# The activation scales of an int8 product: spread by TensorE, or through memory

## What was changed

A tile's scales (all tiles but the last) are stored by ScalarE as 128 floats of a row of a DRAM tensor, right after the tile's turning transfer. At the head of ScalarE's turn for the next batch, one DMA reads both rows of a batch back, broadcast to all 128 partitions, into `as_s`. In the last batch the first tile's row is read alone and the last tile keeps the transpose and the copy. TensorE's waits for `as_copied` go, and VectorE waits for the read (`as_in`).

```diff
--- before.py
+++ after.py
@@ -173,6 +173,7 @@
         mag_ready, mag1_ready, scale_ready, inv_ready = sem("mag_ready"), sem("mag1_ready"), sem("scale_ready"), sem("inv_ready")
         quant_ready, abf_ready = sem("quant_ready"), sem("abf_ready")
         a_turned, bc_done, as_copied = sem("a_turned"), sem("bc_done"), sem("as_copied")
+        scale_stored, as_in = sem("scale_stored"), sem("as_in")
         w8_done, scaled_ready, out_ready = sem("w8_done"), sem("scaled_ready"), sem("out_ready")
 
         def wait_from(engine, semaphore, count):
@@ -214,6 +215,9 @@
         g_upd = lambda b, c: pG[(5 * b + 1 + c) % 2]
 
         acc_use = lambda b, m: 4 * b + m
+
+
+        scales = nc.dram_tensor("scales", (NB, 2 * P), F32, kind="Internal").ap()
 
         block = ctx.enter_context(nc.Block())
 
@@ -459,11 +463,21 @@
                 wait_from(act, y_done, 4 * (b - 1))
                 nc.scalar.copy(ht[:, b % 2, :], pH[:, 0:2 * P]).then_inc(h_cast, 1)
 
-            def copy_scale(t):
+            def store_scale(t):
                 b, j = divmod(t, 2)
-                act.wait_ge(bc_done, t + 1)
+                act.wait_ge(scale_ready, t + 1)
+                act.dma_start(scales[b:b + 1, j * P:(j + 1) * P].rearrange("o n -> n o"), a_scale[:, t:t + 1]).then_inc(scale_stored, 16)
+
+            def spread_scales(b, tiles):
+                act.wait_ge(scale_stored, 16 * (2 * b + tiles))
                 wait_from(act, scaled_ready, 4 * (b - 1))
-                nc.scalar.copy(as_s[:, b % 2, j, :], pH[:, 2 * P:3 * P]).then_inc(as_copied, 1)
+                act.dma_start(as_s[:, b % 2, 0:tiles, :], scales[b:b + 1, 0:tiles * P].rearrange("o (j n) -> o j n", j=tiles
+                              ).to_broadcast([P, tiles, P])).then_inc(as_in, 16)
+
+            def copy_last_scale():
+                act.wait_ge(bc_done, 1)
+                wait_from(act, scaled_ready, 4 * (LAST - 1))
+                nc.scalar.copy(as_s[:, LAST % 2, 1, :], pH[:, 2 * P:3 * P]).then_inc(as_copied, 1)
 
             def turn_a(t):
                 b, j = divmod(t, 2)
@@ -531,17 +545,18 @@
             mask_weights(2)
             integer_of(0)
             turn_a(0)
-            copy_scale(0)
+            store_scale(0)
             integer_of(1)
             turn_a(1)
+            store_scale(1)
             for b in range(1, NB):
                 t = 2 * b
-                copy_scale(t - 1)
+                spread_scales(b - 1, 2)
                 if b < LAST:
                     read_even(b + 1)
                 integer_of(t)
                 turn_a(t)
-                copy_scale(t)
+                store_scale(t)
                 if b < LAST:
                     factor_of_c(b + 1)
                     high_of_c(b + 1)
@@ -549,9 +564,13 @@
                         mask_weights(b + 2)
                     cast_h(b + 1)
                     high_of_batch(b + 1)
+                if b == LAST:
+                    spread_scales(b, 1)
                 integer_of(t + 1)
                 turn_a(t + 1)
-            copy_scale(NT - 1)
+                if b < LAST:
+                    store_scale(t + 1)
+            copy_last_scale()
 
         @block.vector
         def _(dve):
@@ -742,7 +761,7 @@
             def scale_out(b, mp):
                 dve.wait_ge(w8_done, 4 * b + mp + 1)
                 wait_from(dve, out_ready, 4 * b + mp - 1)
-                dve.wait_ge(as_copied, 2 * b + 2)
+                dve.wait_ge(as_in, 16 * (b + 1))
                 if b == 0:
                     dve.wait_ge(kept_in, 16)
                 for m2 in range(2):
@@ -802,10 +821,10 @@
                                                           as_s[:, LAST % 2, j, :], ALU.mult, ALU.mult)
                 last.then_inc(scaled_ready, 1)
 
-            dve.wait_ge(as_copied, NT - 1)
+            dve.wait_ge(as_in, 16 * NB)
             for mp in range(4):
                 scale_tail(0, mp, (pG[0], pG[1], acc[0], acc[1])[mp], 0)
-            dve.wait_ge(as_copied, NT)
+            dve.wait_ge(as_copied, 1)
             for mp in range(4):
                 scale_tail(1, mp, (pY[0], pY[1], pG[0], pG[1])[mp], 0)
 
@@ -934,8 +953,6 @@
             def lora_a(b):
 
                 pe.wait_ge(c_made, b + 1)
-                if b >= 2:
-                    pe.wait_ge(as_copied, 2 * b - 1)
                 wait_from(pe, ht_ready, b)
                 if b == 0:
                     pe.wait_ge(q_ready, 2)
@@ -988,11 +1005,10 @@
                 nc.tensor.matmul(y_bank(t, half)[:, :], ht[:, b % 2, j * P:(j + 1) * P], lora_r[:, half * HALF:(half + 1) * HALF],
                                  start=False, stop=True).then_inc(y_done, 1)
 
-            def spread_scale(t):
-                pe.wait_ge(scale_ready, t + 1)
-                wait_from(pe, as_copied, t)
-                pe.wait_ge(ht_ready, max(2, (t + 1) // 2 + 1) if t + 1 < NT else NB)
-                nc.tensor.transpose(pH[:, 2 * P:3 * P], a_scale[:, t:t + 1].to_broadcast([P, P]), ident[:, :]).then_inc(bc_done, 1)
+            def turn_last_scale():
+                pe.wait_ge(scale_ready, NT)
+                pe.wait_ge(ht_ready, NB)
+                nc.tensor.transpose(pH[:, 2 * P:3 * P], a_scale[:, NT - 1:NT].to_broadcast([P, P]), ident[:, :]).then_inc(bc_done, 1)
 
             def by_w8(b, mp):
                 n = acc_use(b, mp)
@@ -1102,15 +1118,7 @@
             for b in range(1, NB):
                 t = 2 * b
                 bank_free(t, 0)
-                product(t, 0, range(0, 2))
-                if b == 1:
-                    spread_scale(0)
-                product(t, 0, range(2, 4))
-                if b > 1:
-                    spread_scale(t - 1)
-                product(t, 0, range(4, KC))
-                if b == 1:
-                    spread_scale(t - 1)
+                product(t, 0, range(KC))
                 lora_b(t, 0)
                 bank_free(t, 1)
                 product(t, 1, range(KC))
@@ -1120,9 +1128,7 @@
                 by_w8(b - 1, 0)
                 by_w8(b - 1, 1)
                 bank_free(t + 1, 0)
-                product(t + 1, 0, range(0, 2))
-                spread_scale(t)
-                product(t + 1, 0, range(2, 4))
+                product(t + 1, 0, range(0, 4))
                 if b < LAST:
                     low_rank(b + 1)
                     mixing(b + 1)
@@ -1160,7 +1166,7 @@
             pe.wait_ge(scaled_ready, 4 * LAST)
             by_w8_tail(0, 2, acc[0])
             by_w8_tail(0, 3, acc[1])
-            spread_scale(NT - 1)
+            turn_last_scale()
             pe.wait_ge(quant_ready, 2 * NT)
             pe.wait_ge(a_turned, 16 * NT)
             by_w8_tail(1, 0, pY[0])
```

## The computation

```python
y = x @ base_weight.T + base_bias + lora_B(lora_A(x))       # x: after the first layer
mag = max(abs(y), axis=-1)                                   # one number per token
a_s = where(mag == 0, 1.0, mag / 127)
a = clip(round(y / a_s), -128, 127).astype(int8)
acc = a.astype(int32) @ weight.T
x = x + acc * a_s * weight_scale                             # a_s per token, weight_scale per feature
```

## The kernel as it stood

| | |
|---|---|
| profiled execution | 333.07 us, span 331.3 us |
| granted TensorE clock, mean of the span | 0.992 |
| PE busy | 318.3 us (96%) |
| DVE busy | 144.0 us (43%) |
| ACT busy | 75.9 us (23%) |
| POOL busy | 92.0 us (28%) |
| chain that ended last | PE 87%, DVE 3%, SPq 3%, DMA 2% |
| scale transposes, L995 | x16, 271 ns each (median), 82.4 to 322.8 us |
| copies of the scale, ACT L466 | x16, 265 ns each; 37.1 us idle before 15 of them, for PE pH L995 |
| turning transfer of a tile, ACTq L472 | x16, 3.1 us to landing (median; longest 5.0) |

### Its profile

How to read it: one execution, slowest core, us unless ns; L and a number is a source line. 1 busy time by engine, 2 the same in 40 slices (tenths; PEclk the granted TensorE clock), 3 DMA queues, 4 the chain that set the end, 5 groups by cost and what they waited for, 6 DMA issues and landing times.

```text
span 331.3 us, 5297 instructions
## 1 busy us (share of the span) xinstructions
PE 318.3 (96%) x2063; PEld 259.5 (78%) x2063; DVE 144.0 (43%) x322; ACT 75.9 (23%) x160; POOL 92.0 (28%) x84
## 2 busy tenths in 40 slices
PE   6879989999999999999999999999999999999994
PEld 6357677778888888888888878887888888888894
DVE  6041479845251725164324424361527051815064
ACT  2112288223121301131112203130213021401010
POOL 3043000623030531135032703170308130622045
PEclk9979999999999999999999999999999999999998
DMA  7999982192413232513132423233323411031224
GB/s 234 353 352 404 385 248 49 46 342 60 70 34 127 49 115 57 148 33 113 63 116 57 109 87 95 65 79 127 76 85 64 144 32 65 24 97 22 73 34 190
DMA packets 32112, 40.76 MB, mean 123 GB/s; under 512 B 18886, under 2 KB 19142, under 8 KB 31961
## 3 DMA queue, kind: packets, MB, share of 16 engines
q1 hardware_dynamic: 14920, 33.88, 31.1%
q10 hardware_dynamic: 17024, 4.46, 7.6%
q0 software_dynamic: 144, 2.10, 1.7%
HBM read 23.85 MB, written 8.39 MB: 97 GB/s over the span
## 4 chain that ended last, share of the span: by engine, by line
PE 87%; DVE 3%; SPq 3%; DMA 2%; issue 1%; POOL 1%; ACT 1%; POOLq 0%; DVEq 0%
PE pY L953 16%; PE pY L955 16%; PE pY L954 15%; PE acc L1010 15%; DMA a_rows<-in_A_dram 2%; PE pY L964 2%; PE pY L988 2%; PE pG L930 2%; PE pG L931 2%; PE pY L855 1%; PE acc L822 1%; PE acc L953 1%; PE pG L822 1%; PE acc L954 1%; PE acc L955 1%
## 5 line engine op out<-in xcount | busy, mean ns | idle before, releaser
L953 PE MATMUL pY<-wb_hi,x1h 128*128 128x512 f32 x224 | 91.2, 407 | 0.0
L955 PE MATMUL pY<-wb_hi,x1h 128*128 128x512 f32 x224 | 87.7, 392 | 0.0
L954 PE MATMUL pY<-wb_lo,x1h 128*128 128x512 f32 x224 | 87.4, 390 | 0.0
L352 POOL TENSOR_TENSOR x1h<-xr,x1h 128x512 fp32r<-128x512 f32 x30 | 39.6, 1340 | 105.1 <-ACT x1h L450 105.1
L359 POOL TENSOR_TENSOR xr<-scaled,xr 128x512 f32<-128x512 f32 x28 | 35.7, 1288 | 103.5 <-DVE scaled L750 103.5
L727 DVE TENSOR_REDUCE mag<-pY 128x1 f32<-128x512 f32 x30 | 20.6, 689 | 78.3 <-PE pY L988 78.3
L1010 PE MATMUL acc<-a_t,w_t 128*128 128x256 bf16 x448 | 51.3, 273 | 0.0
L955 PEld LDWEIGHTS pY<-wb_hi,x1h 128*128 128x128 f32 x224 | 42.0, 188 | 9.4
L953 PEld LDWEIGHTS pY<-wb_hi,x1h 128*128 128x128 f32 x224 | 42.1, 188 | 9.2
L1010 PEld LDWEIGHTS acc<-a_t,w_t 128*128 128x128 bf16 x448 | 42.7, 98 | 8.0 <-issue 3.3
L954 PEld LDWEIGHTS pY<-wb_lo,x1h 128*128 128x128 f32 x224 | 42.3, 189 | 7.2
(11 more groups left out here) (173 smaller groups left out, 314.8 us busy)
## 6 DMA issues: line engine op xcount, KB each, us to landing
xr<-in_x_dram SPq DMA_DIRECT2D x16, 512.0 KB, 4.1
out_dram<-xr SPq DMA_DIRECT2D x15, 512.0 KB, 3.1
w_t<-in_W_dram SPq DMA_DIRECT2D x8, 512.0 KB, 9.8
wb_raw<-in_Wb_dram SPq DMA_DIRECT2D x8, 512.0 KB, 12.9
xst<-in_x_dram SPq DMA_DIRECT2D x6, 512.0 KB, 11.0
w_t<-in_W_dram POOLq DMA_DIRECT2D x1, 2048.0 KB, 9.0
lora_r<-b SPq DMA_DIRECT2D x24, 64.0 KB, 2.5
r<-ub SPq DMA_DIRECT2D x21, 64.0 KB, 2.4
```

The source lines that it names most:

```text
L352: nc.gpsimd.tensor_tensor(x1h[:, t % 3, ks, 1, :], xr[(t // 2) % 3][:, t % 2, ks, :], x1h[:, t % 3, ks, 0, :].bitcast(F32), ALU.subtract). ...
L953: nc.tensor.matmul(y_bank(t, half)[:, :], hi, wb_hi[:, k, cols], start=(k == 0), stop=False)
L954: nc.tensor.matmul(y_bank(t, half)[:, :], hi, wb_lo[:, k, cols], start=False, stop=False)
L955: nc.tensor.matmul(y_bank(t, half)[:, :], lo, wb_hi[:, k, cols], start=False, stop=False)
```

## Measured

Slower: a run takes 13.7% more time than it did.

| | before | after |
|---|---|---|
| time, us (median of 4 runs each) | 333.81 (332.88 to 334.49) | 382.47 (378.13 to 384.43) |
| profiled execution, us | 333.07 | 378.13 |
| its span, us | 331.3 | 376.3 |
| mean granted clock | 0.992 | 0.943 |
| PE busy, us | 318.3 | 329.3 |

The ratio is 1.137, with a 95% interval of 1.132 to 1.142. It is taken without two of the four runs of after (384.11 and 384.43 us), which lie over 1.5% above the fastest.

The account below looks back on a forecast made before the run. TensorE's gapless matmul stream was taken as the bound: 333.42 us less 1.8 us for fifteen transposes, with nothing given back, sums to 331.6 us. The forecast was 331.7 us, range 330.8 to 333.2 us.

Parts of the forecast that it names:

- TensorE's gain: In TensorE's matmul stream: fifteen of sixteen scale transposes go, 15 x 0.12 = 1.8 us off the path that sets the end.
- 0.12 us per removed transpose: In TensorE's steady stream: two places take 0.46 us, with a transpose between 0.58 us; not its record's 0.27 us.
- nothing given back: At the head of a batch: the added stores and reads were expected to cost none of the 1.8 us gained.
- Small transfers here land in 2.4 us: Scale's store behind ScalarE's turn: 2.4 us landing, with the turn's 3.1 us ahead; store in about 225, read about 228.
- That leaves about 6 us on either, so I expect nothing given back: Head of a batch: read in at about 228; ScalarE's next work starts at 232.16, VectorE needs the scales at 234.19.
- The adverse case: Store and read each land in about 10 us, scales 7 us late for VectorE, half reaching TensorE in seven batches: 356 us.
- a chance of 0.07 for slower: Whole kernel: slower by over 0.5% got 0.07, within 0.5% 0.43, faster by over 0.5% 0.50.

## Looking back

### Why the prediction was wrong

**The cause of the loss.** The change stores a tile's 128 scales as four-byte pieces, side by side in one run of 512 bytes of memory. Such a store lands in 7.9 us (median), and the result's 512 KB store, issued 1.4 to 1.5 us after it by SyncE, lands only behind it: in the five batches where a load that TensorE needs soon hangs on it, in 6.9 to 11.6 us instead of 3.1 us. The load of the next x waits for that landing, and TensorE for the load (28.8 us in all). With the stores alone added to the kernel before, it took 372.9 us against 334.1 us, 1.113 times as long; the whole change takes 1.137 times. With the change's reads but without its stores it took 333.7 us. With the same slow stores, but those of the odd tiles in these five batches issued 10.6 us later, when the load of x was in, it took 333.9 us against 333.6 us.

**TensorE's gain: right in size, but not all of it reached the end.** The prediction read 0.12 us per removed transpose out of the spacing of the matmuls. In the change without its stores a batch takes TensorE 34.41 us instead of 34.68 us, 0.135 us for each of its two transposes, and from the first int8 product to the last, with 13 transposes between them, 220.66 us instead of 222.44 us. The whole kernel showed little of these 1.8 us (333.7 against 334.1 us, ratio 0.998, interval 0.996 to 1.000). One part is seen in the tail: the last tile's turning transfer landed 4.7 us after its issue instead of 3.3 us, which kept TensorE waiting 1.1 us. The changed kernel has the same (4.8 us, a wait of 1.2 us), and in the five kernels that have stores but no reads it landed in 3.0 to 3.3 us; so it was seen only where the reads are, and why was not tried. So "nothing given back" missed here too. The rest is within the interval. (In the profiled execution the setup was 1.8 us longer as well, but the same setup step starts anywhere from 42.40 to 45.60 us in the eight traces, so nothing follows from it.)

**The landing of the store: the term that was mis-sized.** "Small transfers here land in 2.4 us" took the figure of 64 KB transfers from one part of SBUF to another for a store of 128 four-byte pieces to memory. It measured 7.9 us. The same pieces 512 or 64 bytes apart landed in 2.0 us, and 128 pieces of 512 bytes each, side by side, also in 2.0 us. So what is slow is four-byte pieces packed against each other.

**"That leaves about 6 us on either, so I expect nothing given back": the step that failed.** The check was too narrow. It asked when ScalarE and VectorE would miss the new transfers, and there it was about right even with a landing of 7.9 us: VectorE waited for the read back once, 1.4 us. It did not ask what else is in flight beside them. SyncE's store of the result was issued 1.5 us after the place of the new store, and its landing releases the load of x, which had 1.2 us to spare. That chain was to be read from the profile before: result's store at 222.99, load of x at 226.13 and landed at 230.24, TensorE's first use at 231.44. Any delay of a completion there beyond 1.2 us goes to TensorE.

**The adverse case: right condition, wrong path.** It supposed that the store and its read land in about 10 us each, that VectorE waits for them and that half of this reaches TensorE: 356 us. The slow store came (7.9 us; the read took 5.1 us); the loss came through the result's store and was larger, 382.5 us. With a chance of 0.07 for slower it was held far too unlikely, since no row measured a store of that shape.

**The sum of the loss.** The span grew by 45.0 us. From the first int8 product to the last but the tail it is 260.1 us instead of 222.4 us, 37.6 us more: TensorE's idle time grew by 28.8 us in this part (5 waits for x), and its busy time by 9.0 us, although it had less to do, because the granted clock fell around each gap: in the first one TensorE stood from 133.4 to 139.5 us, and the clock was 0.50 of full speed, the 1.2 GHz level, from 135.4 to 145.7 us. Another 6.2 us come ahead of this part, from one load of `lora_r` that was in flight beside the first tile's store and took 8.8 us to land (TensorE idle 4.7 us, then at the lower clock), and 1.2 us in the tail.

```profile
PEld pG L841 <- DMA xr<-in_x_dram: 30.9, 5, 7.8
PE pG L841 <- DMA xr<-in_x_dram: 28.8, 5, 7.4
...
PE pY L1005 <- DMA lora_r<-b: 4.7, 1, 4.7
...
DVE scaled L769 <- DMA as_s<-scales: 1.4, 1, 1.4
```

These are waits of the kernel after, us in total, times, longest: the first three are on TensorE, the last is all that VectorE lost to the read.

**What stays open.** The stores alone give 1.113, the change 1.137, about 8 us more. The two profiled executions show part of it: TensorE waits 28.8 us for x in the change and 24.7 us with the stores alone. In two of the five batches the change issued its read 0.43 and 0.44 us before the load of x, and that load took 6.1 and 5.9 us to land; in the same two batches with the stores alone it took 4.1 and 4.0 us. The 1.2 us in the tail were also seen only in the two kernels with reads. The remainder, and whether the reads or ScalarE's standing is behind all of it, was not tried; the reads without the stores left the kernel at 333.7 us. Open too is why the result's store landed 1.9 to 4.4 us after the scale store in three of the five batches and only 0.4 us after it in the other two.

**Why one transfer's landing waits for another's.** In the changed kernel the result's store issued at 105.43 us follows the scale store issued at 103.69 us increment by increment, from the second on 0.41 to 0.47 us behind, and no result's store that was issued after a scale store landed before it. The Trainium skill, "DMA: Bandwidth & Descriptors", section "Queues, rings and completion order", says that a DMA engine's semaphore increment lands only after every earlier write of that engine, also those of its other queues. This trace agrees, by the increments just told; it is an agreement of order, and does not account for the 1.9 to 4.4 us above. The same page's Specifications table says that transfers under 512 bytes are done by read-modify-write; if so, it did not show in a landing here as long as the pieces were at least 64 bytes apart (2.0 us for four-byte and for 512-byte pieces alike).

### What to carry to other kernels

Before a transfer is added, list what is issued within its landing time on any queue, and read the spare time of whatever waits for those completions; that the new transfer's own reader has time to spare says little. Take the landing of a new shape from a row of the same shape, and when there is none, give the slow case a real chance. A column that goes to memory as single elements should not be packed into one run: with the stores alone, 64 bytes between the elements took the landing from 8.6 to 2.0 us and the kernel from 372.9 to 334.6 us. (The whole change with its scales spread so was not run, nor a read back from such a layout.) Where they must be packed, the store belongs where no urgent transfer follows it.

### What the runs showed of the hardware that was not expected

- 128 four-byte writes side by side in 512 bytes of memory land in 7.9 us (7.1 to 9.6; in the kernel with the stores alone 8.6), the same writes 64 or 512 bytes apart in 2.0 us, and 128 writes of 512 bytes side by side in 2.0 us. In the one looked at, the increments begin 4.0 us after the issue and arrive over 3.8 us; spread over 128 writes that is an estimate of 0.03 us each. Whether they are done one after another is not shown.
- A completion can be held up by another queue's writes though no byte is moving: DMA share 0.00 from 128 to 134 us with a 512 KB store outstanding whose bytes had gone. A load of `lora_r`, which goes from SBUF to SBUF, took 8.8 us beside such a store, against a median of 2.5 us.
- A TensorE gap of 6 us in a matmul stream cost more than itself: with a gap from 133.4 to 139.5 us the granted clock was at 0.50 from 135.4 to 145.7 us. Over the five gaps TensorE was busy 9.0 us longer for less work.
